# Expert tiles of a mixture-of-experts layer: gate and up matrices copied to fixed buffers by a transfer within SBUF

## What was changed

A transfer from SBUF to SBUF copies the gate and up matrices of a tile's expert (128 partitions of 2 KB, 256 KB) to one of four buffers `wst`; SyncE reads the offset and issues it. These matrices are now the stationary operand, and the transposed rows move past them, 128 columns in each matmul, for each half of the outputs and of the features. The hidden values come out transposed, so their transpose on TensorE, its copy on VectorE and the buffers of both go. The loop runs over TILES_MAX = 95 tiles in place of 96. SyncE issues transfers of rows, gathers and stores between the copies of weights.

```diff
@@ -2078,15 +2078,15 @@
 
         w_flat = att.w_all[:].rearrange("p e n -> p (e n)")
         far = (NE - 1) * RECORD
-        w_gu = [w_flat[:, k * 2 * EI:(k + 1) * 2 * EI + far] for k in range(NK)]
+        w_gu = w_flat[:, 0:NK * 2 * EI + far]
         w_d = w_flat[:, NK * 2 * EI:NK * 2 * EI + far + HID]
         e_off = att.e_off
         xin = place("xin", [P, 2, LOADS, ROW], 210688)
         yo = place("yo", [P, OUTS, HID], 221152)
         xT = place("e_xT", [P, 2, HID], 83776)
         sg = place("e_sg", [P, 2, EI], 85824)
-        hh = place("e_h", [P, 2, EI], 86848)
-        hT = place("e_hT", [P, 2, P], 87872)
+        hT = place("e_hT", [P, 3, P], 86848)
+        wst = place("e_wst", [P, 4, NK, 2 * EI], 99840)
         goal_f = place("goal_f2", [P, 2, LOADS], 88896)
         goal_u = place("goal_u", [P, 4, LOADS], 88960, U32)
         spare_i = place("spare_i", [P, TILES_ALL], 89024, I32)
@@ -2094,13 +2094,17 @@
         s = Sems(sem)
         x_in = [s(f"e_x_in{i}") for i in range(2)]
         x_first = [s(f"e_x_first{i}") for i in range(LOADS)]
-        xT_pe, xT_ok, gu_pe, silu_ok, h_ok, hT_pe, hT_ok, y_pe, y_ok = (
-            s("e_xT_pe"), s("e_xT_ok"), s("e_gu_pe"), s("e_silu"), s("e_h_ok"), s("e_hT_pe"), s("e_hT_ok"), s("e_y_pe"),
-            s("e_y_ok"))
+        xT_pe, xT_ok, gu_pe, silu_ok, hT_ok, y_pe, y_ok = (
+            s("e_xT_pe"), s("e_xT_ok"), s("e_gu_pe"), s("e_silu"), s("e_hT_ok"), s("e_y_pe"), s("e_y_ok"))
         goal_t, goal_ok, spare_ok = s("e_goal_t"), s("e_goal_ok"), s("spare_ok")
+        wst_ok = [s(f"e_wst{i}") for i in range(4)]
         stored = [s(f"e_stored{i}") for i in range(OUTS)]
-        b_x, b_gu, b_h, b_y = bank[0:2], bank[2:4], bank[4:6], bank[6:8]
-        TURN = TILES_ALL
+        b_x, b_gu, b_y = bank[0:2], bank[2:4], bank[6:8]
+        TURN = TILES_MAX
+
+        def tiles_of(i):
+
+            return -(-(TURN - i) // OUTS)
 
         def came(eng, i):
 
@@ -2114,28 +2118,35 @@
             for hf in range(2):
                 sp.wait_ge(att.sent[hf], 32 * TOPK * BATCH)
             sp.wait_ge(att.e_row, 1)
-            for g in range(TURN // LOADS):
+            for q in range(LOADS):
+                sp.dma_start(xin[:, 0, q, :], xs[q * P:(q + 1) * P, :]).then_inc(x_first[q], 16)
+            sp.wait_ge(att.w_ok, 16 * 4)
+            for i in range(TURN):
+                at = sp.value_load(e_off[0:1, i:i + 1], min_val=0, max_val=far)
+                if i >= 4:
+                    sp.wait_ge(gu_pe, i - 3)
+                sp.dma_start(wst[:, i % 4, :, :].rearrange("p k n -> p (k n)"),
+                             w_gu[:, bass.ds(at, NK * 2 * EI)]).then_inc(wst_ok[i % 4], 16)
+                g, late = divmod(i + 2, LOADS)
+                if late or g == 0 or g >= TILES_ALL // LOADS:
+                    continue
                 if g == LOADS:
                     sums.reload(sp)
                 if g >= 2:
                     sp.wait_ge(xT_pe, LOADS * (g - 1))
                     sp.wait_ge(goal_ok, g - 1)
-                if g == 0:
-                    for q in range(LOADS):
-                        sp.dma_start(xin[:, 0, q, :], xs[q * P:(q + 1) * P, :]).then_inc(x_first[q], 16)
-                    continue
                 sp.dma_start(xin[:, g % 2, :, :], xs[g * LOADS * P:(g + 1) * LOADS * P, :]
                              .rearrange("(t p) h -> p t h", p=P)).then_inc(x_in[g % 2], 16)
                 for n in range(BATCH - 1):
                     if g * LOADS == DONE_BY[n] + 3 * LOADS:
 
-                        for i in range(OUTS):
-                            sp.wait_ge(stored[i], 16 * DONE_BY[n] // OUTS)
+                        for o in range(OUTS):
+                            sp.wait_ge(stored[o], 16 * DONE_BY[n] // OUTS)
                         sums.load(sp, n)
                     if g * LOADS == DONE_BY[n] + 8 * LOADS:
                         sums.store(sp, n)
             for i in range(OUTS):
-                sp.wait_ge(stored[i], 16 * TURN // OUTS)
+                sp.wait_ge(stored[i], 16 * tiles_of(i))
             sums.load(sp, BATCH - 1)
             for n in range(BATCH - 1):
                 if DONE_BY[n] + 8 * LOADS >= TURN:
@@ -2177,23 +2188,20 @@
                 if 0 <= j < TURN:
                     te.wait_ge(xT_ok, j + 1)
                     if j >= 2:
-                        te.wait_ge(h_ok, j - 1)
-                    for k in range(NK):
-                        m = te.matmul(b_gu[j % 2][:, 0:2 * EI], xT[:, j % 2, k * P:(k + 1) * P],
-                                      w_gu[k][:, bass.ds(off[j], 2 * EI)], start=k == 0, stop=k == NK - 1)
+                        te.wait_ge(hT_ok, j - 1)
+                    te.wait_ge(wst_ok[j % 4], 16 * (j // 4 + 1))
+                    for half in range(2):
+                        for k in range(NK):
+                            m = te.matmul(b_gu[j % 2][:, half * EI:(half + 1) * EI],
+                                          wst[:, j % 4, k, half * EI:(half + 1) * EI], xT[:, j % 2, k * P:(k + 1) * P],
+                                          start=k == 0, stop=k == NK - 1)
                     m.then_inc(gu_pe, 1)
-                j = i - 2
-                if 0 <= j < TURN:
-                    te.wait_ge(h_ok, j + 1)
-                    if j >= 2:
-                        te.wait_ge(hT_ok, j - 1)
-                    te.transpose(b_h[j % 2][:, 0:P], hh[:, j % 2, :], ident[:]).then_inc(hT_pe, 1)
                 j = i - 3
                 if 0 <= j < TURN:
                     te.wait_ge(hT_ok, j + 1)
                     if j >= 2:
                         te.wait_ge(y_ok, j - 1)
-                    te.matmul(b_y[j % 2][:, 0:HID], hT[:, j % 2, :], w_d[:, bass.ds(off[j], HID)],
+                    te.matmul(b_y[j % 2][:, 0:HID], hT[:, j % 3, :], w_d[:, bass.ds(off[j], HID)],
                               start=True, stop=True).then_inc(y_pe, 1)
             te.wait_ge(y_ok, TURN)
             sums.last_tensor(te)
@@ -2209,7 +2217,7 @@
                 if 0 <= j < TURN:
                     act.wait_ge(gu_pe, j + 1)
                     if j >= 2:
-                        act.wait_ge(h_ok, j - 1)
+                        act.wait_ge(hT_ok, j - 1)
                     act.activation(sg[:, j % 2, :], b_gu[j % 2][:, 0:EI], ACT.Silu).then_inc(silu_ok, 1)
                 j = i - 4
                 if 0 <= j < TURN:
@@ -2218,7 +2226,7 @@
                         act.wait_ge(stored[j % OUTS], 16 * (j // OUTS))
                     act.activation(yo[:, j % OUTS, :], b_y[j % 2][:, 0:HID], ACT.Copy).then_inc(y_ok, 1)
                 sums.scalar(act, i)
-            act.wait_ge(goal_ok, TURN // LOADS)
+            act.wait_ge(goal_ok, TILES_ALL // LOADS)
             for i in range(TURN + 4, LAST_STEP):
                 sums.scalar(act, i)
             sums.last_scalar(act)
@@ -2226,7 +2234,7 @@
         def vector(dve):
             dve.wait_ge(spare_ok, 2)
             dve.tensor_copy(sums.rw[:], att.rw[:]).then_inc(sums.rw_ok, 1)
-            for i in range(TURN + 2):
+            for i in range(TURN + 1):
                 if i < TURN and i % LOADS == 0:
 
                     g = i // LOADS
@@ -2249,18 +2257,12 @@
                 j = i - 1
                 if 0 <= j < TURN:
                     dve.wait_ge(silu_ok, j + 1)
-                    if j >= 2:
-                        dve.wait_ge(hT_pe, j - 1)
-                    dve.tensor_tensor(hh[:, j % 2, :], sg[:, j % 2, :], b_gu[j % 2][:, EI:2 * EI],
-                                      ALU.mult).then_inc(h_ok, 1)
-                j = i - 2
-                if 0 <= j < TURN:
-                    dve.wait_ge(hT_pe, j + 1)
-                    if j >= 2:
-                        dve.wait_ge(y_pe, j - 1)
-                    dve.tensor_copy(hT[:, j % 2, :], b_h[j % 2][:, 0:P]).then_inc(hT_ok, 1)
+                    if j >= 3:
+                        dve.wait_ge(y_pe, j - 2)
+                    dve.tensor_tensor(hT[:, j % 3, :], sg[:, j % 2, :], b_gu[j % 2][:, EI:2 * EI],
+                                      ALU.mult).then_inc(hT_ok, 1)
                 sums.vector(dve, i)
-            for i in range(TURN + 2, LAST_STEP):
+            for i in range(TURN + 1, LAST_STEP):
                 sums.vector(dve, i)
             sums.last_vector(dve)
```

## The program it belongs to

```python
probs = jax.nn.softmax(router_logits, axis=-1)
_, sel = jax.lax.top_k(probs + bias_e, K)
rw = jnp.take_along_axis(probs, sel, axis=-1)
rw = rw / jnp.maximum(jnp.sum(rw, axis=-1, keepdims=True), NORM_MIN)
cw = jnp.zeros((T, E), jnp.float32).at[jnp.arange(T)[:, None], sel].set(rw)
g = jnp.einsum('th,ehi->tei', xf, weg)
u = jnp.einsum('th,ehi->tei', xf, weu)
hmid = jax.nn.silu(g) * u * cw[:, :, None]
moe_y = jnp.einsum('tei,eih->th', hmid, wed).reshape(B, S, H)
```

## Baseline

| what | value |
|---|---|
| time, median of 3 runs | 1157.73 us (1157.25 to 1159.36) |
| profiled execution, its own time | 1157.58 us |
| its span | 1155.8 us |
| TensorE busy over the span | 93% |
| idle of TensorE before the first tile's transpose, ended by the first `xin` | 8.99 us, to 961.94 us |
| last gate and up product begins | 1127.7 us |
| DMA from 975 us to 1156 us | 36.35 MB; the queue of SyncE 42.3% and of GpSimd 19.2% of 16 engines' time |

### Its profile

How to read it: one execution, slowest core, us unless ns; L and a number is a source line. 1 busy time by engine, 2 the same in 40 slices (tenths; PEclk the granted TensorE clock), 3 DMA queues, 4 the chain that set the end, 5 groups by cost and what they waited for, 6 DMA issues and landing times.

```text
span 1155.8 us, 21678 instructions
## 1 busy us (share of the span) xinstructions
PE 1072.5 (93%) x7153; PEld 824.0 (71%) x7153; DVE 829.8 (72%) x1987; ACT 681.9 (59%) x1740; POOL 417.7 (36%) x470
## 2 busy tenths in 40 slices
PE   6798999987979999999999999999999886999993
PEld 3556657473758887788878888778888745888772
DVE  4796997978867776787866878768787462344786
ACT  4554556463557775677665766657667623555554
POOL 9511305050252222232553223622227043555552
PEclk9899999998989999999999999999999987999997
DMA  4000000070099000000010000100002924556664
GB/s 140 1 1 1 1 2 1 2 256 2 27 207 209 16 7 1 1 1 1 31 44 1 1 1 20 55 1 1 1 1 70 397 112 147 193 166 223 228 223 155
DMA packets 50507, 85.31 MB, mean 74 GB/s; under 512 B 5344, under 2 KB 41440, under 8 KB 49632
## 3 DMA queue, kind: packets, MB, share of 16 engines
q1 hardware_dynamic: 42720, 62.91, 18.7%
q0 software_dynamic: 7680, 21.01, 5.1%
HBM read 46.07 MB, written 37.83 MB: 73 GB/s over the span
## 4 chain that ended last, share of the span: by engine, by line
PE 81%; DVE 7%; issue 3%; DMA 3%; ACT 3%; POOL 2%; ACTq 0%; POOLq 0%; SPq 0%; DVEq 0%
PE bank L1661 9%; PE bank L1662 8%; PE bank L1663 8%; PE bank L1711 7%; PE bank L2182 7%; PE bank L1736 6%; PE bank L1723 5%; PE bank L417 4%; PE bank L2196 3%; PE bank L441 3%; PE bank L471 3%; PE bank L421 2%; PE bank L445 2%; PE bank L451 2%; PE bank L2172 2%
## 5 line engine op out<-in xcount | busy, mean ns | idle before, releaser
L1851 ACT ACTIVATE pr<-bank,nmax 128x512 f32<-128x512 f32 (+3 forms) x256 | 131.4, 525 | 128.1 <-DVE nmax L1963 127.9
L2055 POOL TENSOR_TENSOR qT<-rc,rs 128x512 f32<-128x512 f32 x64 | 82.3, 1287 | 278.1 <-DVE rs L1926 278.1
L1858 ACT ACTIVATE pr<-pr,rrec 128x512 f32<-128x512 f32 (+3 forms) x256 | 123.0, 551 | 25.5 <-DVE rrec L1969 25.4
L2156 POOL DMA_INDIRECT ys<-yo,goal_u x96 | 93.1, 970 | 83.5 <-ACT yo L2219 50.0
L1963 DVE TENSOR_REDUCE nmax<-bank 128x1 f32<-128x512 f32 (+3 forms) x256 | 108.6, 484 | 11.4 <-PE bank L1713 9.8
L1711 PE MATMUL bank<-kT,qT 128*128 128x384 f32 (+2 forms) x384 | 112.4, 410 | 4.6 <-DVE oT L1980 3.0
L2182 PE MATMUL bank<-w_all,e_xT 128*128 x384 | 104.8, 396 | 1.3 <-ACT e_xT L2207 0.5
L1736 PE MATMUL bank<-pt,v 128*128 128x384 f32 (+2 forms) x384 | 93.6, 379 | 0.0
L1736 PEld LDWEIGHTS bank<-pt,v 128*128 128x128 f32 x384 | 72.7, 189 | 26.5
L1980 DVE TENSOR_TENSOR oT<-bank,oT 128x512 fp32r<-128x512 f32 x64 | 44.2, 690 | 61.4 <-ACT oT L1878 61.2
L1723 PE MATMUL bank<-ident,pr 128*128 128x128 f32 x640 | 82.1, 273 | 5.8 <-ACT pr L1851 3.5
(11 more groups left out here) (389 smaller groups left out, 2850.1 us busy)
## 6 DMA issues: line engine op xcount, KB each, us to landing
xs<-zeros SPq DMA_DIRECT2D x2, 6168.0 KB, 49.8
w_all<-in_we SPq DMA_DIRECT2D x4, 3072.0 KB, 14.2
xin<-xs SPq DMA_DIRECT2D x23, 514.0 KB, 4.1
yg<-ys SPq DMA_DIRECT2D x16, 512.0 KB, 7.9
raw_wq<-in_wq SPq DMA_DIRECT2D x1, 2048.0 KB, 8.6
x<-x1d SPq DMA_DIRECT2D x4, 512.0 KB, 6.9
x1d<-x SPq DMA_DIRECT2D x1, 1536.0 KB, 8.5
ys<-yo,goal_u POOLq DMA_INDIRECT x96, 3.9
```

What stands on the lines that cost most here:

```text
L1851: act.activation(pr[:, n % 2, P_AT[i]:P_AT[i] + (i + 1) * P], score_place(n, i), ACT.Exp, bias=nmax[:, n % 2, i:i + 1], accum_out=rsum[:, ...
L1858: act.activation(a, a, ACT.Copy, scale=rrec[:, n % 2, i:i + 1]).then_inc(p_ok, 1)
L2055: i = pool.tensor_tensor(dst, rc[:, m % 2, :], rs[:, m % 2, :], ALU.add)
L2156: pool.indirect_dma_start(out=ys[:, :], out_offset=bass.IndirectOffsetOnAxis(ap=goal_u[:, i // LOADS % 4, i % LOADS:i % LOADS + 1], axis=0 ...
```

## Expected

TensorE was taken to bound the expert stage. Stalls of 20 to 25 us against 9 us gained, partly hidden, were taken as plus 11 us: 1168 us, range 1147 to 1192 us, chance of slower 0.64.

## Timing with the edit

Run time went up by 3.1%.

The changed kernel takes 1192.07 us (median of 4 runs, 1191.47 to 1195.97) against 1157.49 us beside it: a ratio of 1.0311, 95% interval 1.0286 to 1.0336. It is 34.6 us slower. The profiled execution has a span of 1190.2 us.

The account below looks back on a forecast made before the run.

Parts of the forecast that it names:

- a tile gains 0.05 to 0.11 us, and the dropped tile 1.6 us: Expert stage on TensorE: cheaper tiles give 5 to 10 us over 95 tiles, with the dropped tile 6 to 12 us off.
- 64-column products of an earlier stage: Sixteen fp32 matmuls took 2.00 us, about 0.115 us each after the first result's latency; so eight take 0.92 us.
- the DMA engines stand near 0.98 in quiet stretches: Expert stage: copies add about 0.46 to a share of 0.52, leaving nothing for reload, gathers and stores, about 25 us.
- four bursts stall TensorE by 4 to 5 us each: Residual reload and three gathers share SyncE's queue with the copies; a copy behind each comes late, stalling TensorE 4 to 5 us.
- 7.9 us to land: Time a gather takes to land, with a copy behind it in SyncE's queue.
- a lead of 5.3 us: Time a copy behind a gather has before TensorE needs it: four tiles less one product, about 5.3 us.
- SyncE waits for the first store, about 4 us: SyncE waits for the first store before issuing the next copy: about 4 us more of stall.
- partly hidden: Expert stage: 20 to 25 us of stalls against 9 us gained are partly hidden, taken as plus 11 us.
- 20 to 25 us of stalls against 9 us gained: Expert stage: stalls from four bursts, the first store and a first tile waiting 1 us longer, against TensorE's gain.

## Looking back

### Why the prediction was wrong

The prediction was 1168 us with a range of 1147 to 1192; the measured 1192.07 us lies just outside. The direction held, the size did not: 34.6 us slower where about 11 were forecast.

- The main cause of the measured outcome: TensorE now needs a transfer for every tile, a copy of 256 KB issued at most four tiles ahead, and that copy is late whenever the 2 MB of a gather are on their way or SyncE is held up before it can issue it. In the trace of the change TensorE waits 29.2 us for copies. With all but the first four copies left out the kernel took 1156.11 us, 36.0 us less, a ratio of 0.9995 to the kernel before.
- A second cause is not the copies: SyncE's new loop issues the residual reload just before rows that are soon needed. TensorE waits 6.92 us for these rows, and 6.75 us in the kernel without copies as well. With the reload put back behind the rows before, in the kernel without copies, the time fell from 1156.11 to 1151.05 us.
- Step "a tile gains 0.05 to 0.11 us, and the dropped tile 1.6 us": held. A quiet tile takes 1.545 us against 1.64. The eight matmuls take 0.90 us, in the forecast 0.86 to 0.92 us, which came from 64-column products of an earlier stage.
- Step "the DMA engines stand near 0.98 in quiet stretches": held, a busy share of 0.87 to 1.00.
- Step "four bursts stall TensorE by 4 to 5 us each": failed by its size, 16 to 20 us where the four waits were 6.92, 6.87, 6.61 and 7.45 us, 27.9 us in all. The forecast's own numbers, 7.9 us to land less a lead of 5.3 us, give 2.6 us; where the rest up to 4 or 5 us comes from it does not say. The trace has both numbers otherwise. SyncE spends 2.11 us on issuing the gather, so the copy behind it left only 2.7 us ahead of its use, and it landed after 9.4 us. One of the four was a wait for rows at the reload, which the forecast had as a wait for a copy.
- Step "SyncE waits for the first store, about 4 us": held, 4.61 us. Issuing the store four tiles later gave back about 4 us.
- The clock was put at nothing, without a reason. After each of the five long waits TensorE runs its first products at half speed (2.05 us in place of 1.06), 10.2 us in all by the starts of the products. The kernel before showed it: after its wait of 8.99 us at the start of the stage the granted clock was 0.58 from 965 to 970 us.
- Step "partly hidden": failed. 20 to 25 us of stalls against 9 us gained is a net loss of 11 to 16 us, and this step took it at the low end. Nothing was hidden, because TensorE set the pace and every wait was its own. By the measured terms: 36.1 plus 10.2 minus 10 is 36 us, of which the stage shows 34.8. So some 14 us of the shortfall are stalls that were sized too small, 10 us the clock, and 2 or 3 us the hiding.
- Whether a copy is late by the order of one queue or by the volume on the DMA engines: both, each by itself. With a quarter of the copies' bytes and as many packets, so that the engines had room, TensorE still waited 6.48 us at the first gather where it was 6.87 (1182.39 us, one run). With the bursts on ScalarE's queue and full copies it still waited 3.26 us there (1177.90 us). Both together took 1165.10 us; the bursts spread in SyncE's own queue 1171.40 us. Eight buffers for the copies took 1176.72 us and moved the waits to the rows (32.8 us, 9.0 of them before the first tile). Of the last 9 us, between 1165.10 and 1156.11, 7 are by the trace the wait behind the store and the slow clock after it; no run shows that alone.

### What to carry to other kernels

When a transfer becomes part of every step of the engine that sets the pace, look first at the largest burst that shares its queue and the DMA engines, and count the lead from the moment at which the issuing engine really gets to it, its own issue time for the burst included. Price a wait of several microseconds on TensorE as the wait and the slow clock behind it, here 1.4 to 2.5 us more each. Spread the burst: with the same bytes issued one transfer every one or two tiles TensorE's new waits fell from 36.1 to 16.5 us, only one of them, of 4.78 us, had a low clock behind it, and 21 us came back without a change to the work. And give every stream that shares the queue its lead: with more buffers for the copies alone the wait went to the rows.

### What the runs showed of the hardware

- Eight fp32 matmuls of 128 columns with a new stationary operand each run at 0.11 us apart, 0.90 us for the eight, and four of 256 columns at 0.215, 0.86 us for the four. The same work in twice as many matmuls of half the columns cost 0.04 us more.
- After waits of 4.6 to 7.5 us the first eight matmuls took 2.05 us in place of 1.06, and 1.4 to 2.5 us were lost before the products ran at their old distance.
- The stage did not begin at the same time in every execution. In the kernel with four copies only its first gate and up product began at 968.59 us, in the kernel before at 963.68, and the granted clock from 250 to 360 us was 0.86 and 0.92.
- The issue of one copy holds SyncE's queue for 0.49 us at the median, that of a gather's transfer for 0.43 us, and the four of the first gather took 2.11 us with what stands between them.
- A copy of 256 KB within SBUF lands 4.6 us after its issue at the median, 2.3 at the least and 9.4 at the most:

```profile
e_wst<-w_all SPq DMA_DIRECT2D x95, 256.0 KB, 4.6
...
xin<-xs SPq DMA_DIRECT2D x23, 514.0 KB, 5.2
yg<-ys SPq DMA_DIRECT2D x16, 512.0 KB, 7.7
```

These are the DMA issues of the kernel after (size, median us to landing). The rows take 5.2 us where they took 4.1 before the change, while the gather stays near 8. The median of a transfer says little about its worst place in the queue: 4.6 us lie within the lead of 5.3 us that the forecast counted on, 9.4 us do not.
